# A GNN layer with residual and layer norm: the sum over the edges made in DRAM by copies and adding indirect DMAs in place of one-hot matmuls

## The diff under test

The rows of h are cut into 7 blocks of 2 (and the last group), 5, 10, 16, 24, 35 and 5 groups. For each block x is copied DRAM to DRAM in pieces of 256 rows (512 KB), and the edges are added to the copy by columns: a column is one indirect gather of x[src] into SBUF and one indirect DMA with `compute_op=ALU.add` back to DRAM, at rows given by dst. The edges are laid out so that equal dst stand in different columns, and each adding DMA waits until the one before has landed. The constants give 5, 8, 14, 24, 39, 87 and 150 columns, 327 in all, of 96 rows in the first block, 128 in the next five and 40 in the last. Each column also issues its share of the copies for the block that follows. SyncE loads h tiles once their block is summed. The splits, the one-hots, the matmuls over edges, the addition of x and the table are gone. Another path, for edges that do not fit the layout, is left out here.

```diff
+    groups_in = [2, 5, 10, 16, 24, 35, 5]
+    rows_in = [96] + [P] * (n_blocks - 2) + [40]
+    piece = 2 * P
...
+        def copy_piece(eng, s, q, semaphore):
+            lo, hi = pieces_of(s)[q]
+            rows = (h_dram[s][lo - low_at[s]:hi - low_at[s], :], x[lo:hi, :])
+            if hi - lo == piece:
+                rows = [r.rearrange("(p a) n -> p (a n)", p=P) for r in rows]
+            eng.dma_start(*rows).then_inc(semaphore, 16)
...
+            def load_h(c, i):                                    # SyncE
+                tile = ((0, c), i)
+                if exists(tile):
+                    sp.wait_ge(order_known, 1)
+                    s = block_of_group(c)
+                    sp.wait_ge(summed, 16 * (col_at[s] + cols_of[s]))
+                    wait(sp, ht_done, count(tile) - 2 * TPG)
+                    first = (last_base if c == last else gw * (last - 1 - c)) + i * P - low_at[s]
+                    sp.dma_start(h_rows[c % 2][i][:], h_dram[s][first:first + P, :]).then_inc(h_in[c % 2][i], 16)
...
+            def gather(j):                                       # GpSimd
+                n = rows_in[block_of(j)]
+                pool.indirect_dma_start(nbr[j % n_nbr][0:n, :], None, x,
+                                        bass.IndirectOffsetOnAxis(ap=src_u[0:n, j:j + 1], axis=0)
+                                        ).then_inc(nbr_in[j % n_nbr], 16)
+            def scatter(j):
+                s = block_of(j)
+                n = rows_in[s]
+                pool.wait_ge(nbr_in[j % n_nbr], 16 * (j // n_nbr + 1))
+                pool.indirect_dma_start(h_dram[s], bass.IndirectOffsetOnAxis(ap=row_in[0:n, j:j + 1], axis=0),
+                                        nbr[j % n_nbr][0:n, :], None, compute_op=ALU.add).then_inc(summed, 16)
+            def copies_beside(j):
+                s = block_of(j)
+                if s + 1 < n_blocks:
+                    done, n = j - col_at[s], len(pieces_of(s + 1))
+                    for at in range(pieces_to(s) + n * done // cols_of[s], pieces_to(s) + n * (done + 1) // cols_of[s]):
+                        wait(pool, copied[at % n_copy_sems], 16 * (at // n_copy_sems))
+                        copy_piece(pool, *pieces[at], copied[at % n_copy_sems])
...
+            def add_columns():
+                pool.sem_inc(order_known, 1)
+                for j in range(n_first, n_cols):
+                    if j == col_at[block_of(j)]:
+                        copies_landed(block_of(j))
+                    pool.wait_ge(summed, 16 * j)
+                    scatter(j)
+                    if j + n_nbr - 1 < n_cols:
+                        gather(j + n_nbr - 1)
+                    copies_beside(j)
...
             def transpose(tile):                                 # TensorE
-                i = tile[1]
-                pe.wait_ge(h_done, count(tile))
+                group, i = tile
+                rows = h_rows[group[1] % 2][i]
+                pe.wait_ge(h_in[group[1] % 2][i], 16 * visits(group))
...
                     if exists(tile):
-                        aggregate(tile)
+                        transpose(tile)
                     if group_exists(group):
                         layer1(group, i)
-                    if exists(tile):
-                        transpose(tile)
                     tile = tile_of(plus(group, -1), i)
                     if exists(tile):
                         layer2(tile)
```

More of the change, by code:

```diff
@@ L45, in gnn_layer_with_residual_norm @@
     last_skip = last * gw - last_base
[L46 to L55, removed]
+    assert d == gw and 0 < last_tiles < TPG and 0 <= last_skip < P
     first_looped = 2
@@ L60, in gnn_layer_with_residual_norm, with edges_under, pieces_of @@
     assert n_pairs >= 1
-    fields = 5
-    edge_pairs = nc.dram_tensor("edge_pairs", (n_edges + step_edges * (max_steps + 2), 2), U32, kind="Internal").ap()
+    groups_in = [2, 5, 10, 16, 24, 35, 5]
+    n_blocks = len(groups_in)
+    rows_in = [96] + [P] * (n_blocks - 2) + [40]
+    low_at = [gw * (last - sum(groups_in[:s + 1])) for s in range(n_blocks)]
+    top_at = [n_nodes] + low_at[:-1]
+    assert low_at[-1] == 0
+    def edges_under(row, deviations):
+        q = sqrt(row / n_nodes)
+        return n_edges * q + deviations * (sqrt(n_edges * q * (1 - q)) + 2)
+    base_of = [max(0, floor(edges_under(low, -5))) for low in low_at]
+    cols_of = [ceil((min(n_edges, edges_under(top, 5)) - base) / rows)
+               for top, base, rows in zip(top_at, base_of, rows_in)]
+    base_of = [min(base, n_edges - rows * k) for base, rows, k in zip(base_of, rows_in, cols_of)]
+    base_of[-1] = 0
+    end_of = [base + rows * k for base, rows, k in zip(base_of, rows_in, cols_of)]
+    col_at = [sum(cols_of[:s]) for s in range(n_blocks)]
+    n_cols = sum(cols_of)
+    same_rows = [(rows_in[0], slice(0, cols_of[0])), (P, slice(cols_of[0], col_at[-1])),
+                 (rows_in[-1], slice(col_at[-1], n_cols))]
+    assert end_of[0] == n_edges
+    piece = 2 * P
+    def pieces_of(s):
+        return [(lo, min(lo + piece, top_at[s])) for lo in range(low_at[s], top_at[s], piece)]
+    n_copy_sems = 4
+    n_nbr = 4
+    sorted_rows = 125
+    sorted_cols = n_edges // sorted_rows
+    assert sorted_rows * sorted_cols == n_edges
+    h_dram = [nc.dram_tensor(f"h_block{s}", (top_at[s] - low_at[s] + P, d), F32, kind="Internal").ap()
+              for s in range(n_blocks)]
+    h_whole = nc.dram_tensor("h_whole", (n_nodes + P, d), F32, kind="Internal").ap()
     ctx = ExitStack()
@@ L94, in gnn_layer_with_residual_norm @@
         r_lo = [sb(f"r_lo{a}", [P, kb_n, gw], F32R) for a in range(2)]
[L95 to L108, removed]
+        nbr = [sb(f"nbr{i}", [P, d], F32) for i in range(n_nbr)]
         y_mem, o_mem = sb("y_mem", [P, TPG * d], F32), sb("o_mem", [P, TPG * d], F32)
+        w_stage = [m[:].rearrange("p (k n) -> p k n", n=d) for m in (y_mem, o_mem)]
         y_rows = [y_mem[:, i * d:(i + 1) * d] for i in range(TPG)]
@@ L134, in gnn_layer_with_residual_norm @@
[L134 to L149, removed]
@@ L237, in group_exists, with count @@
             return looped(group) or 0 <= group[1] <= last
-        def tile_no(tile):
+        def count(tile):
             group, i = tile
-            return 2 * TPG * group[0] + TPG * group[1] + i
-        def count(tile):
-            return tile_no(tile) + 1
+            return 2 * TPG * group[0] + TPG * group[1] + i + 1
         def width(group):
@@ L254, in rows_of, with block_of_group @@
             return bass.ds(gw * (last - 1 - group[1]) + i * P - 2 * gw * group[0], P)
+        def block_of_group(c):
+            if c == last:
+                return 0
+            return next(s for s in range(n_blocks) if low_at[s] <= gw * (last - 1 - c))
         def wait(eng, semaphore, value):
@@ L260, in wait, with wait_apart @@
             eng.wait_ge(semaphore, value)
-        def wait_apart(eng, *waits):
-            for _, value in waits:
-                eng.compute_val(value)
+        def wait_apart(eng, semaphore, value):
+            eng.compute_val(value)
             eng.wait_ge(flag_made, 1)
-            for semaphore, value in waits:
-                wait(eng, semaphore, value)
+            wait(eng, semaphore, value)
         def over_groups(eng, body):
@@ L294, in full_steps_of, with load_block @@
-        def full_steps_of(eng, tile):
-            return eng.value_load(tile_row[0:1, bass.ds(fields * tile_no(tile) + 4, 1)], min_val=0, max_val=max_steps)
-        def second_half_of(eng, tile):
-            return eng.value_load(tile_row[0:1, bass.ds(fields * tile_no(tile) + 3, 1)], min_val=0,
-                                  max_val=n_edges + half_p)
-        def load_edges(eng, tile):
-            i = tile[1]
-            first, second = first_of(eng, tile), second_half_of(eng, tile)
-            wait_apart(eng, (onehot_done, count(tile) - TPG), (nbr_in[i], 16 * number(tile[0])))
-            eng.dma_start(edges_in[i][0:half_p, :], edge_pairs[bass.ds(first, half_p), :]
-                         ).then_inc(edges_in_done[i], 16)
-            eng.dma_start(edges_in[i][half_p:P, :], edge_pairs[bass.ds(second, half_p), :]
-                         ).then_inc(edges_in_done[i], 16)
+        def load_block(eng, s, semaphore):
+            n, k = rows_in[s], cols_of[s]
+            part = slice(base_of[s], base_of[s] + n * k)
+            for tile, edges in ((edge_dst, dst), (edge_src, src)):
+                eng.dma_start(tile[0:n, col_at[s]:col_at[s] + k], edges[part].rearrange("(r c) -> r c", c=k)
+                              ).then_inc(semaphore, 16)
@@ L336, in _ @@
-            sp.wait_ge(info_made, 1)
-            sp.dma_start(tile_row[:].rearrange("o (p c) -> o p c", p=P), tile_info[:].rearrange("p t c -> p (t c)")
-                         ).then_inc(table_in, 16)
-            sp.wait_ge(table_in, 16)
-            def load_further_edges(tile):
-                kind, s = kind_of(sp, tile), tile[1] % 2
```

(195 more changed lines are left out.)

475 lines of the change are left out of this document (121 added, 354 removed).

## What the kernel has to compute

```python
def gnn(h, edge_index, W1, b1, W2, b2):
    send, rec = (edge_index[0], edge_index[1])
    agg = jax.ops.segment_sum(h[send], rec, num_segments=h.shape[0])
    x = h + agg
    x = jax.nn.relu(x @ W1 + b1)
    return x @ W2 + b2

# x: (50000, 512) fp32; src, dst: (25000,) int32; W1, W2: (512, 512); b1, b2: (512,)
# src is uniform over the nodes; dst = floor(50000 * u**2), sorted: low nodes have most edges
out = _layernorm(x + gnn(x, stack([src, dst]), W1, b1, W2, b2), axis=-1)
```

## Where the time went without the edit

| What | Value |
|---|---|
| time, median of 3 runs (lowest to highest) | 2677.03 us (2675.89 to 2677.51) |
| span of the profiled execution | 2675.3 us |
| TensorE matmul busy | 2566.5 us, 96% |
| VectorE busy | 2379.3 us, 89% |
| ScalarE busy | 1508.2 us, 56% |
| GpSimd busy | 1172.4 us, 44% |
| DMA, mean | 124 GB/s, 330.95 MB |
| HBM read, written | 225.93 MB, 102.60 MB |
| chain that ended last | PE 88%, POOL 4%, issue 4%, POOLq 1%, DVE 1% |

### One profiled run, no edit

One profiled execution on the slowest core, in us unless ns is written; L12 is line 12 of the kernel. 1 busy time (PEld: TensorE's weight loads), 2 busy tenths in 40 slices (PEclk: granted clock), 3 DMA queues, 4 the chain that ended last, 5 costly groups with the idle time before them and its releaser, 6 DMA issues.

```text
span 2675.3 us, 58973 instructions
## 1 busy us (share of the span) xinstructions
PE 2566.5 (96%) x11594; PEld 2039.2 (76%) x11595; DVE 2379.3 (89%) x4353; ACT 1508.2 (56%) x2743; POOL 1172.4 (44%) x1463
## 2 busy tenths in 40 slices
PE   2999999999999999999999999999999999998869
PEld 1777877877888778778778887788888888876547
DVE  4899999999999999999999999999999999976526
ACT  2565656656666665656566665656565555544314
POOL 4444444443444444444444444344434434577760
PEclk9999999999999999999999999999999999999969
DMA  4334333333343333333333334333433433455431
GB/s 122 109 120 130 123 126 127 123 130 119 126 126 127 127 122 130 119 130 121 128 124 125 127 122 130 119 130 119 129 121 121 127 119 118 139 150 143 129 111 62
DMA packets 223602, 330.95 MB, mean 124 GB/s; under 512 B 92278, under 2 KB 92778, under 8 KB 223338
## 3 DMA queue, kind: packets, MB, share of 16 engines
q1 hardware_dynamic: 128186, 103.55, 13.8%
q0 software_dynamic: 36848, 120.34, 13.3%
q10 hardware_dynamic: 58304, 104.79, 11.6%
HBM read 225.93 MB, written 102.60 MB: 123 GB/s over the span
## 4 chain that ended last, share of the span: by engine, by line
PE 88%; POOL 4%; issue 4%; POOLq 1%; DVE 1%; DMA 0%; SPq 0%; ACT 0%; DVEq 0%
PE bank L877 39%; PE bank L890 38%; PE bank L863 6%; PE bank L855 3%; POOL lo_hi L443 1%; POOL w_stage L464 1%; POOL nbr L433 1%; PE bank L851 1%; PE bank L835 1%; PE bank L822 1%; POOL more_onehot L469 1%; POOLq L291 0%; POOLq L287 0%; POOL more_src L459 0%; POOLq L260 0%
## 5 line engine op out<-in xcount | busy, mean ns | idle before, releaser
L433 POOL DMA_INDIRECT nbr<-in_x_dram,edges_in x391 | 460.7, 1178 | 1030.3 <-issue 635.5
L538 ACT ACTIVATE relu_f<-bank,b_col 128x512 f32<-128x512 f32 x392 | 269.6, 688 | 843.0 <-PE bank L877 843.0
L443 POOL TENSOR_TENSOR lo_hi<-nbr,hi_lo 64x512 fp32r<-64x512 f32 x391 | 503.3, 1287 | 336.3 <-ACT lo_hi L518 332.2
L890 PE MATMUL bank<-w_hi,r_hi 128*128 128x512 f32 x1564 | 649.4, 415 | 0.0
L877 PE MATMUL bank<-ht_hi,w_hi 128*128 128x512 f32 x1568 | 631.6, 403 | 2.3 <-DVE ht_lo L757 0.5
L877 PE MATMUL bank<-ht_lo,w_hi 128*128 128x512 f32 x1568 | 621.8, 397 | 0.0
L877 PE MATMUL bank<-ht_hi,w_lo 128*128 128x512 f32 x1568 | 621.5, 396 | 0.0
L890 PE MATMUL bank<-w_hi,r_lo 128*128 128x512 f32 x1564 | 618.1, 395 | 0.0
L890 PE MATMUL bank<-w_lo,r_hi 128*128 128x512 f32 x1564 | 616.8, 394 | 0.0
L713 DVE TENSOR_SCALAR onehot<-iota_f,base_of,edges_in 128x128 fp32r<-128x128 f32 x391 | 422.3, 1080 | 4.5 <-DMA edges_in<-edge_pairs 4.5
L738 DVE TENSOR_TENSOR h_rows<-bank,x_rows 128x512 f32<-128x512 f32 x391 | 267.4, 684 | 124.6 <-PE bank L851 99.5
(11 more groups left out here) (95 smaller groups left out, 2901.7 us busy)
## 6 DMA issues: line engine op xcount, KB each, us to landing
x_rows<-in_x_dram SPq DMA_DIRECT2D x391, 256.0 KB, 2.7
out_dram<-o_mem ACTq DMA_DIRECT2D x390, 256.0 KB, 2.1
edges_in<-edge_pairs SPq DMA_DIRECT2D x778, 0.5 KB
nbr<-in_x_dram,edges_in POOLq DMA_INDIRECT x391, 4.0
w_stage<-in_L_gnn_W_dram ACTq DMA_DIRECT2D x2, 1024.0 KB, 5.4
w_stage<-in_x_dram,more_src POOLq DMA_INDIRECT x64, 3.4
more_in<-edge_pairs SPq DMA_DIRECT2D x32, 2.0 KB, 2.1
b_rows<-in_L_gnn_b_dram ACTq DMA_DIRECT2D x1, 256.0 KB, 7.0
```

The costliest lines, as they stand in the source:

```text
L433: pool.indirect_dma_start(nbr[i][:], None, x, bass.IndirectOffsetOnAxis(ap=edges_in[i][:, 0:1], axis=0)).then_inc(nbr_in[i], 16)
L443: nc.gpsimd.tensor_tensor(lo_hi[i % 2][0:half_p, :], nbr[i][0:half_p, :], hi_lo[i % 2][0:half_p, :].bitcast(F32), ALU.subtract).then_inc(l ...
L538: nc.scalar.activation(relu_f[i % 2][:, 0:n], l1_ps[i % 2][:, 0:n], ACT.Relu, bias=b1_col[:, i:i + 1]).then_inc(relu_done, 1)
L890: ins = nc.tensor.matmul(l2_ps[i % 2][:], r[:, k, i * P:(i + 1) * P], w[:, k, :], start=(t == 0 and k == 0), stop=(t == 2 and k == kb_n - 1))
```

## Timing with the edit

The kernel now needs 7.1% less time.

The changed kernel takes 2486.88 us (median; 2485.04 to 2490.3 us), before 2677.0 us: a ratio of 0.9292, with a 95% interval of 0.9279 to 0.9305, so 190 us less. The forecast was 2455 us, in a range of 2415 to 2570.

A forecast was written before the change was run, and what follows sets the result against it. The prediction took TensorE to bound the kernel: 391 tiles at 6.03 us, 2358 us, plus 95 us for the start, the stall for the second block and the drain, gave about 2455 us, with a range of 2415 to 2570 us.

The forecast's parts named there:

- A tile should come down to 6.03 us, and 391 tiles to 2358 us: TensorE's steady part: a tile drops from 6.26 to 6.03 us by losing the 0.23 us edge sum; 391 tiles take 2358 us.
- At the old pace they were 2448 us: TensorE before the change: 391 tiles at 6.26 us each, 2448 us of the kernel's 2675 us.
- I put the start, that stall and the drain at 95 us together: Time beside the tiles: start, TensorE's stall for the second block (ready at about 120 us) and drain, 95 us in all.
- I estimate 6 to 7 us for a column: GpSimd's serial chain of 327 adding DMAs: 6 to 7 us a column, since an addition must also read and write DRAM.
- The forecast's bound for the last block: Last block, wanted at about 2310 us: the columns reach it if they average under 6.9 us.
- The way to the other side: Adding DMAs slower than allowed or queued behind copies: at 8 us a column, about 2770 us; chance of slower 0.13.

## Afterwards

### Why the prediction was right in its direction and 32 us low in its sum

The main cause of the gain is that TensorE, which bounds the kernel, lost the edge sum: its products and its waits for them. Of the 190 us (2677.0 to 2486.9), 108 us are the further steps for tiles with more than 128 edges: with those steps alone left out, the kernel before took 2568.9 us. About half of these are products (54.2 us busy), and about half are waits of TensorE for GpSimd's one-hots and splits and for a gather (45 us). The other 82 us are a balance. Against that kernel the change saves 0.33 us a tile: from the matmuls counted in the steady part, 2200 us for 345.5 tiles against 2100 us for 347.8, that is 6.37 and 6.04 us a tile. Of this, 0.23 us are the edge product that every tile has and 0.07 us, on average, the late ht_lo. Over 391 tiles this is 129 us. What the spans hold beside the tiles grew from 76 us (2567 - 391 x 6.37) to 122 us (2483 - 391 x 6.04), so 46 us are taken back, nearly all at the start: with nobody waiting for the columns the changed kernel took 50 us less.

**"A tile should come down to 6.03 us, and 391 tiles to 2358 us" held.** The trace has 6.04 us, and the pace was the same with all copies and adding DMAs taken out, and with TensorE's old order. The two layers and the transposes set it: their pieces in the chain of waits, 2.80, 2.80 and 0.44 us, add up to it.

**"At the old pace they were 2448 us" was too little.** The forecast read 6.26 us from one tile. In one tile of every four, layer 1 took 3.06 us against 2.79, since VectorE, 89% busy, made the low part of the transposed rows (ht_lo) at the last moment; the average was 6.33 us. This did no harm to the sum, which was built from the new pace, but the gain was shared out wrongly, and the share of the low nodes' steps was never priced.

**"I put the start, that stall and the drain at 95 us together" is the step that failed.** The gain on TensorE and the wait for the second block were seen rightly, but this term was too small. The changed kernel's span is 2483 us, and 391 tiles are 2362 us: 122 us are left, 27 more than the forecast had. Three things were mis-sized or missing.

- The cover for the wait. The forecast said that two groups, 48 us of work, are not enough until the second block is ready at 120 us. TensorE did start again at 119 us, but by then it had done 48 matmuls of layer 1 and the transposes of two groups, only 15 us by their pace, so 104 us were lost by then. TensorE's queue is in order, and the transposes of the third group, which need the second block, stand ahead of layer 1 of the second group. With all 48 us done, 72 us would have been lost; with the 5.9 us that follow TensorE's last matmul that makes 78 us, so I estimate that the forecast's 95 us had 17 us in hand for the 32 us that the cover fell short.
- A second stall of 7.4 us at 221 us, with another 2 us for the lower clock behind it, was not foreseen. SyncE's queue is in order too: its load of the third block's h waited for the columns, and the x loads of running groups waited behind it for 31 us.
- About 1.5 us for the low clock after the first long stall, 0.50 granted from 100 to 120 us: twelve matmuls in 4.30 us, not 2.80.

With nobody waiting for the columns, but all of them issued, the kernel took 2437.2 us: the waits cost 50 us. With the copies, gathers and adding DMAs gone too it took 2408.8 us: the other 28 us are the edge check, which ended at 31.0 us there and at 61.6 us beside that traffic. In the changed kernel itself it ended at 51.8 us.

**"I estimate 6 to 7 us for a column" was near, and a little high on average.** 327 columns ran from 15.9 to about 1918 us, 5.8 us each: 7.1 us in the second block, with 512 KB copies beside them, and 4.6 us in the last, with 40 rows and no copies. With copies of an eighth the size, and nobody waiting for the columns, the second block's came 5.7 us apart, against 7.6 us with full copies. (The forecast's bound for the last block, under 6.9 us a column, is 7.0 by its own figures: 2310 - 60 us over 322 columns. Nothing hangs on it.)

**The way to the other side did not come.** It needed 8 us a column and a last block ready at 2640 us. The last column was issued at 1913 us, 344 us before the first load that needed it.

### What to carry to other kernels

When work is moved off the bounding engine to a slow serial chain beside it, two things are to be read from the program: the average pace of the chain against its last deadline, and what has to be ready first. Here the average had 344 us to spare, and the waits for the second and the third block still cost 50 us. For each such stall follow the in-order queues: what useful work stands behind the waiting instruction, on the compute engine and on the engine that issues its loads. And take a steady pace over a whole period (a group), not over one neighbouring pair.

### What the runs showed of the hardware

- An indirect DMA that adds into DRAM landed 5.2 us after its issue (median of 327), an indirect gather beside it 4.5 us; their instructions took 1.56 and 1.01 us on GpSimd. The add costs little more than the gather, but each must wait for the one before, and a chain of such adds ran at 4.6 us a piece in the last block (40 rows, no copies beside) and at 7.1 us in the second (128 rows, with copies). The Trainium skill, "DMA: Bandwidth & Descriptors", section "Rules for kernel authors", says why the wait is there: an accumulating DMA reads its destination and writes it later, and another write that lands in between is lost. No run here tried it without the wait.
- A small load can land very late beside full DMA engines. The load for the edge check (85 KB) landed in 12.57 us with no copies, gathers and adding DMAs, in 20.50 us with GpSimd's copies at 64 KB and in 31.79 us with them at 512 KB, though ScalarE's queue issued it. This agrees with the Trainium skill, "DMA: Bandwidth & Descriptors", section "Issuing engines are not separate DMA queues", by which DMAs of all issuers run on the same 16 engines and interleave.
- Full DMA engines did not touch TensorE's pace: it did 466 matmuls in 100 us at a DMA share of 1.01 and 464 at 0.42; from 300 to 2400 us it did 4176 of layer 1 at a share of 0.72, and 4164 at 0.41.
